# Four stores of the keys to DRAM move from SyncE's queue to ScalarE's queue

## The chip, the cores and the metric

The kernel runs on one core of a Trainium2 chip. The metric is the device time of one execution in microseconds (us). For the kernel before, three runs gave a median of 333.72 us (331.01 to 337.68). One more execution was profiled: it took 333.33 us, of which 331.6 us are the span from its first to its last instruction.

## The reference, cut to what matters

`x` is 16 batches of 256 tokens by 256 features in float32, `cond_512` a conditioning row of 128 numbers for each batch. Four layers are added to `x` in turn:

```
x = x + L0(x, cond)   # keys = modulated_linear(x); each token has 16 heads of 16 numbers;
                      # scores = keys keys^T / 4 among the 16 heads of one token; softmax;
                      # out = scores @ keys; then a second modulated_linear
x = x + L1(x, cond)   # modulated linear 256x256, clipped to +-256
x = x + L2(x, cond)   # modulated down projection to 64, relu, modulated up projection, residual
x = x + L3(x, cond)   # a 256x256 matrix of rank 30 made from cond, and a bias
```

`modulated_linear` scales the weight matrix by a row made from `cond` and normalises it. In L0 query, key and value are the same tensor, the keys. The attention is within a token, over its 16 heads: for each of the 4096 tokens a 16x16 matrix of scores.

## The kernel before, in words

The work is cut into 8 steps of two batches (512 tokens). The step whose keys are being made is called `a`, the step whose attention runs is `s` (one behind), and the step whose layers run, from the output projection of L0 to the result, is `c` (one behind `s`). `steps` (before the engines' programs) gives each engine the same list of calls of its own `body(s, stages)`. The letters say which parts a call has: `X` loads and transposes the input of step s+2, `K` makes the keys of step s+1 (from s = 1 on), `P` prepares them, `B` is the attention of step s, `C` the layers of step s-1. There is no scheduler: each engine does its instructions in the order in which they are written, and semaphores tie them together.

The keys of a step go through these stations:

- TensorE multiplies the transposed input with the modulated weights (`project_keys`, L996). ScalarE evacuates the product in four pieces into `keys` (`keys_evacuate`, L593, semaphore `keys_ev`). Before it overwrites `keys` it waits for the stores of the step before (`st_keys`).
- VectorE and GpSimd split float32 keys into three bfloat16 parts: `part_h` (L738, VectorE), `rest` = keys - part_h (L489, GpSimd), `part_m` (L743) and `part_l` (L748, both VectorE).
- SyncE's `spread` copies the parts into `gram` (L372): twelve copies of 264 KB within the on-chip memory, six of `part_h`, four of `part_m`, two of `part_l`. In `gram` one partition holds one number of a head and one of its parts, so that a single bfloat16 matmul of 98 rows gives float32-like scores (`scores`, L1018). TensorE waits for all twelve copies of a step before its first score of that step.
- SyncE also stores the float32 keys to DRAM in four stores of 128 KB (L355) and loads them back in another layout as `keys_v` (L385, 512 KB). TensorE needs `keys_v` for `values` (L1034), the product with the softmaxed scores. The load waits for all four stores.

The order of SyncE's queue in a call of `body` is: load of `x_in` (L392), then `spread` with two stores, six copies of `part_h`, four of `part_m`, two stores, two copies of `part_l`, the load of `keys_v`, then the four copies `o_t<-o_rows` (L405), which wait until VectorE has evacuated the last attention output (L789), the two rows of gates (L336 and L339), and the store of the result (L413). `o_t` is the input of `project_o` (L1064). SyncE waits for one semaphore at a time, and what is queued behind a wait stays behind it.

ScalarE's order in a call with all stages is: an exponential (L599), `keys_evacuate`, eight copies of the softmaxed scores onto the diagonal blocks `diag` (L610), an exponential, the evacuation of layer 1 (`evacuate_l1`, L618, in two halves), an exponential (L599, chunk 3), a relu (L650), four `diag` copies, an evacuation (L656), four `diag` copies, the evacuations of the next input (L576) and of the result (L666), and an exponential. ScalarE issues no DMA.

Of the kernel before, what the change touches and what calls it, by code (L numbers as in the profile page):

```python
# [29 lines left out]
P = 128  # L30
# [13 lines left out]
def following(s):  # L44
    return Step(s.i + 1, 1 - s.par, s.uses + s.par)
# [6 lines left out]
def wait(eng, sem, count):  # L52

    if count <= 0:
        return
    eng.wait_ge(sem, count)


def cond_resid_kernel(nc, x, cond, ka_w, ka_b, k_w, k_b, oa_w, oa_b, o_w, o_b, w1, b1, la_w, la_b,
# [12 lines left out]
    CH = 4  # L72
# [15 lines left out]
    keys_dram = nc.dram_tensor("keys_dram", (2, 4, H, 2, D, G), F32, kind="Internal").ap()  # L88

    with ExitStack() as ctx:  # L90
        def sb(name, shape, dt=F32):
            return ctx.enter_context(nc.sbuf_tensor(name, shape, dt))

        def sem(name):
            return ctx.enter_context(nc.semaphore(name))
# [26 lines left out]
        keys = sb("keys", [P, KC, T])  # L122
# [47 lines left out]
        def rest_banks(c):  # L170

            return pa if c.i == STEPS - 1 else pc
# [15 lines left out]
        st_keys = [sem(f"st_keys{p}") for p in range(2)]  # L188
# [38 lines left out]
        keys_ev = sem("keys_ev")  # L227
# [65 lines left out]
            body(Step(STEPS, 0, STEPS // 2), "C")  # L293


        @block.sync
        def _(sp):
            def load(dst, src, s):
# [43 lines left out]
            def mask_rows(par):  # L342
                for side in range(2):
                    for t in range(NB):
                        sp.dma_start(gram[96:98, par, side, :, t, 0:N],
                                     mask[96:98, side, N * t:N * (t + 1)].unsqueeze(1).to_broadcast([2, H, N]))\
                            .then_inc(ld_mask[par], 16)

            def spread(a):

                evacuated, read, split, stored = 4 * (a.i + 1), CH * (a.i - 1), a.i + 1, 64 * (a.uses + 1)
                sp.wait_ge(keys_ev, evacuated)

                def store_keys(q):
                    sp.dma_start(keys_dram[a.par, q].rearrange("j t d g -> d (j t) g"),  # L355
                                 keys[:, :, :].rearrange("p b (t q g) -> p (b t) q g", t=2, q=4)[:, :, q, :])\
                        .then_inc(st_keys[a.par], 16)

                start = a.i == 0
                if not start:  # L360
                    store_keys(0)
                    store_keys(1)
                wait(sp, g_mm, read)
                if a.i == 1:
                    sp.wait_ge(su_u, UCH)
                    mask_rows(1)
                for c, done in (("h", h_done), ("m", m_done), ("l", l_done)):
                    sp.wait_ge(done, split)
                    for side, order in enumerate((LEFT_PARTS, RIGHT_PARTS)):
                        for g, o in enumerate(order):  # L370
                            if o == c:
                                sp.dma_start(gram[g:PARTS * D:PARTS, a.par, side], part[c][:, :, :, :])\  # L372
                                    .then_inc(ld_gram[a.par], 16)
                    if c == "m" and not start:
                        store_keys(2)
                        store_keys(3)
                if start:
                    for q in range(4):
                        store_keys(q)

                    sp.wait_ge(su_rows_ev, 3)
                    sp.dma_start(rows_dram, row_sb[0:B, :]).then_inc(st_rows, 16)
                sp.wait_ge(st_keys[a.par], stored)
                wait(sp, av_mm, read)
                sp.dma_start(keys_v[:, a.par, :, :], keys_dram[a.par].rearrange("q j t d g -> (q j t) d g"))\  # L385
                    .then_inc(ld_keys[a.par], 16)
# [172 lines left out]
        def _(act):  # L559
# [52 lines left out]
            def evacuate_l1(c, o):  # L612

                act.wait_ge(c2_mm, 2 * c.i + o + 1)
                for b in range(NB):
                    t = slice(N * b, N * (b + 1))
                    k = 12 + 2 * o + b
                    act.activation(y[:, o, t], rest_banks(c)[:, o, t], ACT.Identity, bias=bias1[:, o:o + 1],  # L618
                                   scale=table_c[:, c.i, k:k + 1]).then_inc(c2_ev, 1)

            def body(s, stages):
                c = preceding(s)
                ends = s.i == STEPS - 1
                if "B" in stages:
                    exponent(s, 1)
                if "K" in stages:
                    keys_evacuate(following(s))
                if "B" in stages:
                    spread_diagonal(s, 0)
                    spread_diagonal(s, 1)  # L630
                    exponent(s, 2)
                if ends:
                    exponent(s, 3)
                if "C" in stages:
                    if c.i == 0:
                        act.wait_ge(su_tab, 7)
                    wait(act, x2_done, 2 * c.i)
                    evacuate_l1(c, 0)
                if ends:
                    spread_diagonal(s, 2)  # L640
                if "C" in stages:
                    evacuate_l1(c, 1)
                if "B" in stages and not ends:
                    exponent(s, 3)
                if ends:
                    spread_diagonal(s, 3)
                if "C" in stages:
                    act.wait_ge(c3_mm, c.i + 1)
                    wait(act, c6_mm, 2 * c.i)
                    act.activation(act2[:, :], rest_banks(c)[:, 1, 0:N], ACT.Relu).then_inc(act_done, 1)  # L650
                if "B" in stages and not ends:
                    spread_diagonal(s, 2)
                if "C" in stages:
                    act.wait_ge(c5_mm, c.i + 1)
                    wait(act, c6_mm, 2 * c.i)
                    act.activation(y3[:, :], rest_banks(c)[:, 0, 0:N], ACT.Identity, bias=table_c[:, c.i, 16:17])\  # L656
                        .then_inc(y3_done, 1)
                if "B" in stages and not ends:
                    spread_diagonal(s, 3)
                if "X" in stages:  # L660
                    x_evacuate(following(following(s)))
                if "C" in stages:
                    wait(act, st_out, 16 * c.i)
                    for n, b in enumerate((1, 0)):
                        act.wait_ge(c6_mm, 2 * c.i + n + 1)
                        act.activation(out_sb[:, 2 * b:2 * b + 2, :].rearrange("p q f -> p (q f)"), rest_banks(c)[:, b, :],  # L666
                                       ACT.Copy).then_inc(out_ev, 1)
                if "S" in stages:
                    exponent(following(s), 0)
# [580 lines left out]
```

## Time and profile before

| | |
|---|---|
| median of 3 runs | 333.72 us (331.01 to 337.68) |
| profiled execution, its own time | 333.33 us |
| its span | 331.6 us |
| TensorE matmul busy | 254.0 us, 77% |
| VectorE busy | 212.1 us, 64% |
| ScalarE busy | 160.3 us, 48% |
| GpSimd busy | 134.7 us, 41% |
| mean granted TensorE clock | 0.875 of full |

[...] A name with q behind it, as SPq or ACTq, is an engine's sequencer, which issues DMAs. [...] The chain of waits starts at the last instruction and follows back what released each step.

### The profile page before, as it was taken

What the parts mean: (1) busy time and instruction counts of PE and PEld (TensorE: products, weight loads), DVE (VectorE), ACT (ScalarE), POOL (GpSimd) and SP (SyncE); (2) the same over time, 40 slices, a digit from 0 to 9 for tenths busy, and PEclk for the clock granted to TensorE, in tenths of its full rate; (3) what the DMA queues carried; (4) which work ended last, traced back from release to release, by engine and by line L of the source; (5) the groups of instructions that cost most, each with busy time, mean ns of one, the idle gap of its engine ahead of it and who ended that gap; (6) DMA issues with size and microseconds to landing.
All of it is one profiled execution on the core that took longest, in us unless ns stands there. A gap on an engine that the chain in (4) does not pass through costs nothing.

```text
span 331.6 us, 9369 instructions
## 1 busy us (share of the span) xinstructions
PE 254.0 (77%) x3981; PEld 195.4 (59%) x3981; DVE 212.1 (64%) x356; ACT 160.3 (48%) x278; POOL 134.7 (41%) x136
## 2 busy tenths in 40 slices
PE   3859963529489869869987998699699686864873
PEld 2716752417268658648856885587488475743642
DVE  0216466944259978957996899589869973861220
ACT  2413327522335856555764758294838443571021
POOL 8420405421761534722751575155527522540210
PEclk9766785755899999997998999799979996979889
DMA  6996986997898267978796879779888956005201
GB/s 168 399 225 157 223 199 149 208 223 139 172 204 236 71 128 196 222 215 199 192 227 177 202 185 242 171 206 234 209 198 194 242 135 142 20 1 83 93 0 63
DMA packets 62120, 57.60 MB, mean 174 GB/s; under 512 B 26768, under 2 KB 47296, under 8 KB 61950
## 3 DMA queue, kind: packets, MB, share of 16 engines
q1 hardware_dynamic: 61822, 56.78, 71.6%
q8 instruction: 31, 0.51, 0.7%
q0 software_dynamic: 256, 0.22, 0.2%
q14 instruction: 11, 0.09, 0.1%
HBM read 17.79 MB, written 8.92 MB: 81 GB/s over the span
## 4 chain that ended last, share of the span: by engine, by line
PE 30%; SPq 26%; DMA 17%; issue 10%; DVE 7%; POOL 5%; ACT 3%; ACTq 0%; POOLq 0%; DVEq 0%
SPq L372 14%; DMA gram<-part_l 12%; PE psum L1064 8%; SPq L299 6%; PE psum L996 6%; PE psum L1018 5%; DMA o_t<-o_rows 3%; DMA up_row<-rows_dram 3%; SPq L405 2%; PE psum L1074 2%; PE psum L1034 2%; SPq L355 2%; ACT diag L610 2%; PE psum L1115 2%; DVE z L760 1%
## 5 line engine op out<-in xcount | busy, mean ns | idle before, releaser
L610 ACT ACTIVATE diag<-z_t 32x512 f32<-32x512 f32 x128 | 80.2, 626 | 23.0 <-DVE z_t L777 20.4
L482 POOL TENSOR_TENSOR z<-z,row_inv 128x512 f32<-128x512 f32 x32 | 35.3, 1104 | 102.5 <-DVE row_inv L770 102.5
L599 ACT ACTIVATE z<-z 128x512 f32<-128x512 f32 x32 | 20.2, 632 | 81.1 <-DVE z L760 81.0
L1018 PE MATMUL psum<-gram 98*32 98x32 bf16 x2048 | 38.3, 245 | 20.3 <-DMA gram<-part_l 12.2
L1034 PE MATMUL psum<-diag,keys_v 128*16 128x128 f32 x1024 | 37.5, 297 | 20.0 <-ACT diag L610 20.0
L1018 PEld LDWEIGHTS psum<-gram 98*32 98x32 bf16 x2048 | 35.1, 158 | 26.8 <-issue 12.4
L1034 PEld LDWEIGHTS psum<-diag,keys_v 128*16 128x16 f32 x1024 | 28.5, 113 | 28.7 <-ACT diag L610 20.0
L1064 PE MATMUL psum<-o_t,w_mod 128*128 128x256 f32 x128 | 33.2, 418 | 10.0 <-DMA o_t<-o_rows 8.8
L996 PE MATMUL psum<-x_t,w_mod 128*128 128x256 f32 x128 | 39.6, 477 | 0.4 <-DVE w_mod L896 0.4
L789 DVE COPY o_rows<-psum 128x512 f32<-128x512 f32 x32 | 33.4, 1043 | 5.3 <-PE psum L1034 4.9
L1064 PEld LDWEIGHTS psum<-o_t,w_mod 128*128 128x128 f32 x128 | 26.7, 212 | 15.8 <-DMA o_t<-o_rows 9.7
L996 PEld LDWEIGHTS psum<-x_t,w_mod 128*128 128x128 f32 x128 | 30.8, 248 | 6.5 <-issue 0.4
L757 DVE TENSOR_REDUCE row_max<-psum 128x16 f32<-128x512 f32 x32 | 21.4, 669 | 18.5 <-PE psum L1018 18.5
L495 POOL TENSOR_TENSOR w_mod<-w_t,table_c 128x1024 f32<-128x1024 f32 x16 | 30.0, 1897 | 4.7 <-DVE x L806 4.7
L1074 PE MATMUL psum<-x,w_mod 128*128 128x256 f32 x128 | 29.8, 386 | 1.0 <-DVE x L797 1.0
L777 DVE STREAM_TRANSPOSE z_t<-z 128x512 f32<-128x512 f32 x32 | 22.5, 702 | 11.1 <-POOL z L482 11.1
L797 DVE SCALAR_TENSOR_TENSOR x<-psum,table_c,x_res 128x256 f32<-128x256 f32 x32 | 14.0, 479 | 22.9 <-PE psum L1064 22.1
L1074 PEld LDWEIGHTS psum<-x,w_mod 128*128 128x128 f32 x128 | 23.7, 190 | 4.9 <-DVE x L797 1.4
L767 DVE TENSOR_REDUCE row_sum<-z 128x16 f32<-128x512 f32 x32 | 21.7, 678 | 5.9 <-ACT z L599 4.9
L618 ACT ACTIVATE y<-psum,bias,table_c 128x256 f32<-128x256 f32 x32 | 16.2, 558 | 15.2 <-PE psum L1074 15.2
L760 DVE TENSOR_TENSOR z<-psum,row_max 128x512 f32<-128x512 f32 x32 | 22.1, 691 | 1.1
L489 POOL TENSOR_TENSOR rest<-keys,part_h 128x1024 f32<-128x1024 f32 x8 | 17.1, 2138 | 10.9 <-DVE part_h L738 10.9
(115 smaller groups left out, 335.6 us busy)
## 6 DMA issues: line engine op xcount, KB each, us to landing
gram<-part_h SPq DMA_DIRECT2D x48, 264.0 KB, 5.6
gram<-part_m SPq DMA_DIRECT2D x32, 264.0 KB, 7.5
gram<-part_l SPq DMA_DIRECT2D x16, 264.0 KB, 6.7
x_in<-in_x_dram SPq DMA_DIRECT2D x8, 512.0 KB, 10.6
keys_dram<-keys SPq DMA_DIRECT2D x32, 128.0 KB, 6.7
keys_v<-keys_dram SPq DMA_DIRECT2D x8, 512.0 KB, 3.5
o_t<-o_rows SPq DMA_DIRECT2D x32, 128.0 KB, 4.3
out_dram<-out_sb SPq DMA_DIRECT2D x8, 512.0 KB, 9.1
```

The source lines that it names most:

```text
L372: sp.dma_start(gram[g:PARTS * D:PARTS, a.par, side], part[c][:, :, :, :])\
L482: pool.tensor_tensor(z[:, b], z[:, b], row_inv[:, b, :].unsqueeze(2).to_broadcast([P, GC, 32]), ALU.mult).then_inc(norm_done, 1)
L495: pool.tensor_tensor(w_mod[n][:, :, :, :], w_t[:, n].unsqueeze(1).to_broadcast([P, NB, KC, F]), styles.unsqueeze(3).to_broadcast([P, NB, K ...
L610: act.activation(diag[r, b, :, r], z_t[r, b], ACT.Copy).then_inc(diag_done, 1)
L760: dve.tensor_tensor(z[:, b], scores, row_max[:, b, :].unsqueeze(2).to_broadcast([P, GC, 32]), ALU.subtract).then_inc(z_done, 1)
L777: dve.transpose(z_t[:, b].rearrange("p g j -> p (g j)"), z[:, b].rearrange("p g j -> p (g j)"))\
L789: dve.tensor_copy(dst, src).then_inc(o_ev, 1)
L996: last = mm(pa[:, o, N * b:N * (b + 1)], w_mod[0][:, b, c, o * P:(o + 1) * P], x_t[:, c, N * b:N * (b + 1)], start=(c == 0), stop=(c == KC ...
L1018: last = mm(psum[32 * q:32 * q + 32, SC + n % 2, 32 * g:32 * g + 32], left[:, :, q * G + grp], right[:, :, q * G + grp], start=True, stop= ...
L1034: last = mm(psum[32 * c:32 * c + D, OB + n % 2, P * r:P * (r + 1)], keys_v[:, s.par, :, c * GC + n * 4 + r], diag[:, n % 2, c * 4 + r, :], ...
L1064: last = mm(rest_banks(c)[:, o, N * b:N * (b + 1)], w_mod[1][:, b, k, o * P:(o + 1) * P], src, start=(k == 0), stop=(k == KC - 1))
L1074: last = mm(rest_banks(c)[:, o, N * b:N * (b + 1)], w_mod[2][:, b, k, o * P:(o + 1) * P], x1[:, k, N * b:N * (b + 1)], start=(k == 0), sto ...
```

## The change

In steps 1 to 7, SyncE no longer stores the keys. ScalarE does, with the same four stores, placed in its program behind the second half of `evacuate_l1`; in the call for s = 0, which has no layers, they stand behind the exponential of chunk 2. Step 0 keeps its stores on SyncE behind its copies. SyncE's wait for `keys_ev` goes from `spread` into `store_keys`, so `part_h` waits for `h_done`, `g_mm`, and nothing else.

```diff
+        def store_keys(eng, a):
+
+            eng.wait_ge(keys_ev, 4 * (a.i + 1))
+            for q in range(4):
+                eng.dma_start(keys_dram[a.par, q].rearrange("j t d g -> d (j t) g"),
+                              keys[:, :, :].rearrange("p b (t q g) -> p (b t) q g", t=2, q=4)[:, :, q, :])\
+                    .then_inc(st_keys[a.par], 16)
...
             def spread(a):
 
-                evacuated, read, split, stored = 4 * (a.i + 1), CH * (a.i - 1), a.i + 1, 64 * (a.uses + 1)
-                sp.wait_ge(keys_ev, evacuated)
-
-                def store_keys(q):
...
+                read, split, stored = CH * (a.i - 1), a.i + 1, 64 * (a.uses + 1)
                 start = a.i == 0
-                if not start:
-                    store_keys(0)
-                    store_keys(1)
                 wait(sp, g_mm, read)
...
-                    if c == "m" and not start:
-                        store_keys(2)
-                        store_keys(3)
                 if start:
-                    for q in range(4):
-                        store_keys(q)
+                    store_keys(sp, a)
...
                 if "C" in stages:
                     evacuate_l1(c, 1)
+                if "P" in stages:
+                    store_keys(act, following(s))
                 if "B" in stages and not ends:
                     exponent(s, 3)
```

SyncE's queue in a step from 2 on, the piece between the load of `x_in` and the load of `keys_v`, before:

```order
L355 DMA keys_dram<-keys 16x32x64 [waits keys_ev]
L355 DMA keys_dram<-keys 16x32x64
L372 DMA gram<-part_h 16x8x1056 [waits h_done,g_mm]
L372 DMA gram<-part_h 16x8x1056 x5
L372 DMA gram<-part_m 16x8x1056 [waits m_done]
L372 DMA gram<-part_m 16x8x1056 x3
L355 DMA keys_dram<-keys 16x32x64 x2
L372 DMA gram<-part_l 16x8x1056 [waits l_done]
L372 DMA gram<-part_l 16x8x1056
```

The same piece after the change:

```order
L371 DMA gram<-part_h 16x8x1056 [waits h_done,g_mm]
L371 DMA gram<-part_h 16x8x1056 x5
L371 DMA gram<-part_m 16x8x1056 [waits m_done]
L371 DMA gram<-part_m 16x8x1056 x3
L371 DMA gram<-part_l 16x8x1056 [waits l_done]
L371 DMA gram<-part_l 16x8x1056
```

The two stores ahead of `part_h` and the two ahead of `part_l` are gone from this queue; the twelve copies stand in a row.

ScalarE's queue from the exponential of chunk 2 (`z<-z`) through layer 1's evacuation (`y<-psum`) to the relu (`act<-psum`) and the first diagonal copy, before:

```order
L599 ACTIVATE z<-z 128x512 [waits z_done]
L618 ACTIVATE y<-psum,bias,table_c 128x256 [waits c2_mm,x2_done]
L618 ACTIVATE y<-psum,bias,table_c 128x256
L618 ACTIVATE y<-psum,bias,table_c 128x256 [waits c2_mm]
L618 ACTIVATE y<-psum,bias,table_c 128x256
L599 ACTIVATE z<-z 128x512 [waits z_done]
L650 ACTIVATE act<-psum 128x256 [waits c6_mm,c3_mm]
L610 ACTIVATE diag<-z_t 32x16x32 [waits av_mm,zt_done]
```

The same piece after the change:

```order
L594 ACTIVATE z<-z 128x512 [waits z_done]
L613 ACTIVATE y<-psum,bias,table_c 128x256 [waits c2_mm,x2_done]
L613 ACTIVATE y<-psum,bias,table_c 128x256
L613 ACTIVATE y<-psum,bias,table_c 128x256 [waits c2_mm]
L613 ACTIVATE y<-psum,bias,table_c 128x256
L300 DMA keys_dram<-keys 16x32x64 [waits keys_ev]
L300 DMA keys_dram<-keys 16x32x64 x3
L594 ACTIVATE z<-z 128x512 [waits z_done]
L647 ACTIVATE act<-psum 128x256 [waits c6_mm,c3_mm]
L605 ACTIVATE diag<-z_t 32x16x32 [waits av_mm,zt_done]
```

Four DMA issues now stand between layer 1's evacuation and the exponential of chunk 3.

## Rows read from the trace of the kernel before

**Rows 1.** Chain of waits on the page: share of the span by line.

```profile
SPq L372 14%; DMA gram<-part_l 12%; PE psum L1064 8%; SPq L299 6%; PE psum L996 6%; PE psum L1018 5%; DMA o_t<-o_rows 3%; DMA up_row<-rows_dram 3%; SPq L405 2%; PE psum L1074 2%; PE psum L1034 2%; SPq L355 2%; ACT diag L610 2%; PE psum L1115 2%; DVE z L760 1%
```

**Rows 2.** Timeline of SyncE's queue in one step: start, duration in us, issues.

```profile
183.12 0.87 SPq L339 DMA_DIRECT2D up_row<-rows_dram  x1
...
187.27 2.98 SPq L355 DMA_DIRECT2D keys_dram<-keys  x2
190.34 6.07 SPq L372 DMA_DIRECT2D gram<-part_h  x6
196.46 3.46 SPq L372 DMA_DIRECT2D gram<-part_m  x4
199.96 1.42 SPq L355 DMA_DIRECT2D keys_dram<-keys  x2
201.43 2.05 SPq L372 DMA_DIRECT2D gram<-part_l  x2
208.61 0.33 SPq L385 DMA_DIRECT2D keys_v<-keys_dram  x1
208.99 3.97 SPq L405 DMA_DIRECT2D o_t<-o_rows  x4
```

**Rows 3.** Timeline of the engines in the same step; idle time before, and releaser, in brackets.

```profile
185.27 1.98 ACT L593 ACTIVATE keys<-psum,biases,table_a 128x256 f32<-128x256 f32 x4
187.27 0.77 DVE L738 CAST part_h<-keys 128x1024 bf16<-128x1024 f32 x1 [0.91 <-ACT keys L593]
192.39 1.22 DVE L748 TENSOR_TENSOR part_l<-rest,part_m 128x1024 bf16<-128x1024 f32 x1
192.87 1.47 POOL L506 TENSOR_TENSOR w_down<-down_sb,down_row 128x128 f32<-128x128 f32 x2 [2.59 <-DMA up_row<-rows_dram]
...
207.43 1.02 DVE L789 COPY o_rows<-psum 128x512 f32<-128x512 f32 x1
210.12 2.33 PE L1018 MATMUL psum<-gram 98*32 98x32 bf16 x128 [2.79 <-DMA gram<-part_l]
212.38 4.72 PE L996 MATMUL psum<-x_t,w_mod 128*128 128x256 f32 x16
216.93 3.62 PE L1064 MATMUL psum<-o_t,w_mod 128*128 128x256 f32 x16
```

**Rows 4.** Timeline of SyncE's queue, first two stores of the last step that has them.

```profile
248.66 1.39 SPq L355 DMA_DIRECT2D keys_dram<-keys  x2
```

**Rows 5.** Windows of the same step: busy times, granted clock, DMA share, GB/s.

```profile
189.00:193.00 4.00, 4.00 (x77) 3.31 (x77) 3.83 (x7) 3.69 (x7) 1.41 (x2) 1.00 0.46 112
...
195.00:209.00 14.00, 11.11 (x220) 8.15 (x212) 12.90 (x20) 8.70 (x16) 8.53 (x8) 1.00 1.04 229
```

**Rows 6.** Timeline of ScalarE in the same step, where the stores will stand.

```profile
194.50 1.03 ACT L618 ACTIVATE y<-psum,bias,table_c 128x256 f32<-128x256 f32 x2 [0.45 <-PE psum L1074]
199.31 0.63 ACT L599 ACTIVATE z<-z 128x512 f32<-128x512 f32 x1 [3.79 <-DVE z L760]
```

**Rows 7.** Line L355, all stores: issue duration in ns (min/median/max), first and last start.

```profile
L355 SPq DMA_DIRECT2D keys_dram<-keys x32: 567/740/2537, 37.4 to 260.6; - x32
```

**Rows 8.** Timeline of SyncE's queue, the four stores of step 0 in a row.

```profile
37.45 4.49 SPq L355 DMA_DIRECT2D keys_dram<-keys  x4
```

**Rows 9.** DMA issues: engine, count, KB each, median us from issue to landing.

```profile
o_t<-o_rows SPq DMA_DIRECT2D x32, 128.0 KB, 4.3
...
gram<-in_L_cond_W_dec_dram SPq DMA_DIRECT2D x1, 3855.0 KB, 16.2
...
up_rows<-n_L_cond_up_project_dram POOLq DMA_DIRECT2D x2, 64.0 KB, 10.3
```

**Rows 10.** Timeline of the first call (s = 0), from the copies of part_l on.

```profile
67.40 1.29 SPq L372 DMA_DIRECT2D gram<-part_l  x2
73.58 0.35 SPq L385 DMA_DIRECT2D keys_v<-keys_dram  x1
...
81.47 0.21 POOL L539 TENSOR_TENSOR table_c<-ybias,b_dec_c 128x8 f32<-128x8 f32 x1 [13.44 <-DMA ybias<-u_dram]
```

More of the change, by code:

```diff
@@ L349, in spread @@
             def spread(a):
-                evacuated, read, split, stored = 4 * (a.i + 1), CH * (a.i - 1), a.i + 1, 64 * (a.uses + 1)
-                sp.wait_ge(keys_ev, evacuated)
-                def store_keys(q):
-                    sp.dma_start(keys_dram[a.par, q].rearrange("j t d g -> d (j t) g"),
-                                 keys[:, :, :].rearrange("p b (t q g) -> p (b t) q g", t=2, q=4)[:, :, q, :])\
-                        .then_inc(st_keys[a.par], 16)
+                read, split, stored = CH * (a.i - 1), a.i + 1, 64 * (a.uses + 1)
                 start = a.i == 0
-                if not start:
-                    store_keys(0)
-                    store_keys(1)
                 wait(sp, g_mm, read)
```

## The prediction, made before the changed kernel ran

> **What bounds the kernel now.** The chain of waits, by line [rows 1], is led by SyncE's copies into `gram` (14% of the span in issuing them, 12% in the landing of the last), ahead of every matmul line. So the next view is the timeline of one step, SyncE's queue [rows 2] beside the engines [rows 3]. It is to be read as two loops, each a little over 30 us long.
>
> The keys' loop: the keys are evacuated at 187.25 (185.27 + 1.98), the two stores are issued until 190.25, the twelve copies and two more stores until 203.48, the last copy lets TensorE go at 210.12 after 2.79 us of idling, two chunks of scores take 2.3 us, and `project_keys` (212.38, 4.72 us) makes the next keys. The output's loop: `project_o` starts at 216.93, behind `project_keys`, and needs `o_t`; its four copies are issued at 208.99 to 212.96, and with a median of 4.3 us to landing [rows 9] the last is there at about 217.3. So while TensorE visibly waits for `gram` alone, the other loop has next to no slack. That is the reading on which the size of my forecast rests: a gain in the first loop is worth only what the second also gives.
>
> The windows [rows 5] say what the transfers do meanwhile. From 189 to 193 us the DMA share is 0.46, from 195 to 209 it is 1.04 at 229 GB/s. The copies are held up at their start, and then the DMA engines are the limit.
>
> **The change part by part.**
>
> *Two stores ahead of `part_h` go.* `part_h` is ready at 188.04 (187.27 + 0.77) and its first copy is issued at 190.34 [rows 2, 3]: 2.3 us earlier from now on. The pair of stores takes 2.98 us here and 1.39 us in the last of the steps [rows 2, 4], where only 0.7 us are to be had. I cost this at 2.3 us less in each of steps 3 to 6 and 0.7 in step 7; steps 1 and 2 belong to the start, below.
>
> *Two stores ahead of `part_l` go.* They took 1.42 us of issuing. The queue is then ahead of the DMA engines anyway (share 1.04), so by itself this gives 0. `part_l` exists at 193.61 [rows 3]; twelve copies issued every 0.65 us from 188.04 on reach it at 194.5, so the split is not late next.
>
> *The four stores come back from ScalarE.* ScalarE ends layer 1's evacuation at 195.53 and would issue them at once [rows 6], in the middle of the saturated stretch. The pair that used the half-idle stretch now takes 256 KB of the full one: at 229 GB/s 1.1 us. The other pair was there already: 0. Net in the landing of `gram`: 2.3 - 1.1 = 1.2 us earlier in steps 3 to 6, and 0.7 - 1.1 = 0.4 us later in step 7.
>
> [...]
>
> *What of it counts.* The output's loop gives up only what holds `o_t`: 208.61 less the evacuation's end at 208.45 (207.43 + 1.02), and whatever a less crowded end of the stretch saves. I bound a step's gain by 0 below and 1.2 above and take the middle, 0.6, since neither loop's row is nearer; in five steps, 3 to 7, that is 3.0 us.
>
> *ScalarE's four issues.* No ScalarE row shows one. SyncE's rows bound it: 0.57 us at least, 0.74 in the middle, 2.54 at most [rows 7]. I take 0.74 with 0.04 between, 3.1 us for four, since ScalarE's queue is empty at that point. They lie in its idle time of 3.79 us before the exponential of chunk 3 [rows 6], so the cost is 0 and 0.7 us of cover is left. Behind the four stand that exponential, the relu and eight diagonal copies on which `values`, and with it `o_t`, wait: from 0.95 us each on, all excess is paid in full in the output's loop.
>
> *The first call.* Here GpSimd waits 13.44 us for what SyncE issues behind `keys_v`, and `keys_v` waits for the stores from 68.69 to 73.58 [rows 10]. The stores were ahead of the two copies of `part_l`; from ScalarE's queue they share the DMA engines with copies from the whole row. If they end behind these, 528 KB at 229 GB/s is 2.3 us later; if they land first, SyncE gets up to 4.9 us back. The nearest row for a second queue is `up_rows`: 64 KB on GpSimd's queue took 10.3 us beside the 3,855 KB load that took 16.2 [rows 9], so a second queue is not served first. I take 1.2 us later.
>
> **The sum**: -3.0 + 1.2 = -1.8 us. Against the profiled execution's own 333.33 us that is 331.5. The median of the runs is 0.4 us higher, so I predict **332 us**.
>
> **The rivals.**
>
> *Faster: the stores land early.* If ScalarE's packets are through in the stretch's first half, SyncE's wait ahead of `keys_v` is gone, `keys_v` is loaded before `o_t` is ready, and both loops lose 1.6 us (1.2, and 0.4 between 208.61 and the first `o_t`) in five steps, 8.0, and the first call gains 3: 333.5 - 11 = 322.5 us. For it: SyncE idles 5.1 us in the rows before 208.61. Against it: the row of `up_rows`, and a share of 1.04. Chance 0.15.
>
> *Slower: ScalarE is held.* The mechanism is the issue time of the four stores in the saturated stretch. SyncE's pairs there took up to 2.98 us, and four stores of step 0 in a row took 4.49 [rows 8]. At 1.5 us each four take 6.0, 2.2 more than the idle time, in six steps 13 us; with 3 us gained, 333.5 + 10 = 344 us. It decides from 0.95 us each on. At SyncE's maximum, 10.2 us, it would be 6.4 us a step and 372 us, which I leave out, since ScalarE's queue starts empty. [...] Chance 0.13.
>
> *Slower: the stores land late.* They lie behind the copies, `keys_v` and, behind it in the same queue, `o_t` wait for them. If they land with the last copy, 210.1 instead of 208.6, `o_t` comes 1.5 us later, less the 0.2 of slack, in five steps 6.5, and 2.3 in the first call: 333.5 + 8.8 = 342 us. Against it: keys that come earlier pull their stores earlier too, which gives most of it back. Chance 0.12.
>
> [...] Chance 0.22.
>
> **How the numbers follow.** The forecast has 0.38. Under 2% of 333.7 us, 6.7 us, a measurement of this kernel can hardly be told from no change. Faster by more than that, under 327.0, are the first rival and a sliver of the forecast with a full 1.2 us per step: 0.18. Slower, over 340.4, are the two slower rivals, of which some part ends below: 0.19. Within is the rest, 0.63. The range has to hold 8 in 10: it goes from 325, which takes in the forecast's upper bound (1.2 us in five steps is 6, and a first call at its best), to 343, which takes in late stores, and leaves out most of the fast rival and of the held ScalarE.
>
> **What would show it.** In the timeline of a middle step, the first copy of `part_h` about 0.1 us behind the cast of `part_h`, not 2.3; the DMA share over 0.7 in the four microseconds behind it; the landing of the last `part_l` 21 to 22 us behind the end of the keys' evacuation, against 22.9 (210.12 - 187.25); four issues on ScalarE's queue in 3 to 4 us; the idle time before the exponential of chunk 3 down from 3.8 to under 1, and TensorE waiting for `o_t` at `project_o`, which it does not now in that step. The forecast is wrong if an issue takes ScalarE over 1 us, if `keys_v` is issued much before or after the last attention output, or if the time from one `project_keys` to the next falls by more than 1.2 us a step or grows.

## The result

The changed kernel is slower: 345.04 us (median of 4 runs, 341.27 to 348.63) against 333.75 us before (median of 4, the three of the table above and one more), a ratio of 1.033 (95% interval 1.019 to 1.047). The forecast was 332 us, within what counts as no change, with a range of 325 to 343. The profiled execution has a span of 344.2 us, 12.6 more than before. Here and below, ratios and their intervals leave disturbed executions out and medians do not, so that the two can differ by a per cent or more: two of four executions remain for the changed kernel with `keys_v` behind the gates, four of ten each for its partner with all stores on SyncE and for the kernel with `up_row` in two DMAs, and the profile of this last one, of a disturbed execution, is read for its waits and transfers and not for its time.

First the chain of waits on the page of the kernel after, share of the span by line:

```profile
PE psum L1061 12%; DMA o_t<-o_rows 10%; DMA keys_dram<-keys 8%; PE psum L1071 7%; ACTq L300 7%; SPq L308 5%; SPq L400 5%; PE psum L1031 3%; PE psum L1015 3%; DMA gram<-part_l 3%; SPq L371 2%; ACT diag L605 2%; DVE o_rows L786 2%; PE psum L1112 2%; ACT y L613 2%
```

Beside [rows 1]: the copies into `gram` fell from 14% and 12% to 2% and 3%. So what the change aimed at no longer leads the chain. In their place stand the landing of `o_t` (3% to 10%), the landing of the stores and ScalarE's issuing of them (`ACTq L300`). The chain now runs through the output's loop.

The page's groups for `project_o` and the scores, before (busy us, mean ns, idle time before them and what ended it):

```profile
L1018 PE MATMUL psum<-gram 98*32 98x32 bf16 x2048 | 38.3, 245 | 20.3 <-DMA gram<-part_l 12.2
L1064 PE MATMUL psum<-o_t,w_mod 128*128 128x256 f32 x128 | 33.2, 418 | 10.0 <-DMA o_t<-o_rows 8.8
```

and after:

```profile
L1061 PE MATMUL psum<-o_t,w_mod 128*128 128x256 f32 x128 | 39.9, 481 | 20.4 <-DMA o_t<-o_rows 19.1
L1015 PE MATMUL psum<-gram 98*32 98x32 bf16 x2048 | 38.3, 245 | 10.5 <-DMA gram<-part_l 5.0
```

TensorE's wait for `gram` gave up 7.2 us and its wait for `o_t` took 10.3. And the same 128 matmuls of `project_o` were busy 6.7 us longer (33.2 to 39.9), though they read and write the same amount of data; the last section shows the clock at which they ran.

SyncE's queue and the engines in the step that answers to [rows 2, 3], timeline of after (start, duration, what; idle time before in brackets):

```profile
187.53 1.02 ACT L588 ACTIVATE keys<-psum,biases,table_a 128x256 f32<-128x256 f32 x2 [0.23 <-PE psum L993]
189.35 5.61 SPq L371 DMA_DIRECT2D gram<-part_h  x6
195.01 4.10 SPq L371 DMA_DIRECT2D gram<-part_m  x4
...
199.15 1.62 SPq L371 DMA_DIRECT2D gram<-part_l  x2
...
211.42 1.01 DVE L786 COPY o_rows<-psum 128x512 f32<-128x512 f32 x1
...
212.40 2.30 PE L1015 MATMUL psum<-gram 98*32 98x32 bf16 x128 [1.08 <-DMA gram<-part_l]
212.97 0.34 SPq L380 DMA_DIRECT2D keys_v<-keys_dram  x1
213.35 4.96 SPq L400 DMA_DIRECT2D o_t<-o_rows  x4
...
222.24 5.41 PE L1061 MATMUL psum<-o_t,w_mod 128*128 128x256 f32 x16 [3.89 <-DMA o_t<-o_rows]
```

The first copy goes out 0.8 us behind the keys (188.55), 0.1 us behind `part_h`, as predicted. The last copy is issued at 200.77, 12.2 us behind the keys, against 16.2 before. But the scores start 23.85 us behind the keys; before it was 22.87. Four microseconds of issuing were saved and the landing is 1.0 us later. And `project_o`, which followed `project_keys` at once in [rows 3], now waits 3.89 us for `o_t`.

ScalarE in the same step, timeline of after; it answers to [rows 6]:

```profile
196.94 0.54 ACTq L300 DMA_DIRECT2D keys_dram<-keys  x1
...
197.52 5.73 ACTq L300 DMA_DIRECT2D keys_dram<-keys  x3
...
200.48 0.69 DVE L757 TENSOR_TENSOR z<-psum,row_max 128x512 f32<-128x512 f32 x1
...
203.30 0.63 ACT L594 ACTIVATE z<-z 128x512 f32<-128x512 f32 x1 [5.33 <-issue]
```

VectorE has the input of the exponential ready at 201.17. ScalarE is issuing stores until 203.25. The exponential starts 2.1 us behind its input, and the view says of the idle time before it "issue", where [rows 6] said VectorE.

How often, from the waits of after and the durations of line L300:

```profile
ACT z L594 <- issue: 31.1, 6, 5.6
...
L300 ACTq DMA_DIRECT2D keys_dram<-keys x28: 543/984/3987, 56.9 to 266.3; - x28
```

Six exponentials begin with such a wait: one in the first call (4.1 us) and those of the last five steps that have stores (5.2 to 5.6 us each, of which about 3.8 were idle before too). The longest issue is 3.99 us; in the last five steps it is the fourth store each time.

### The profile page after: what moved, and what is told of

The parts are those of the page before. It is cut to its first block, busy times and chain, and to the rows that moved or that the text cites. A ratio compares the mean times of both kernels' runs of the same rounds, so it can differ in the third digit from the quotient of the medians.

```text
span 344.2 us, 9369 instructions
## 1 busy us (share of the span) xinstructions
PE 259.3 (75%) x3981; PEld 198.9 (58%) x3981; DVE 210.0 (61%) x356; ACT 160.0 (46%) x278; POOL 131.9 (38%) x136
## 4 chain that ended last, share of the span: by engine, by line
PE 32%; DMA 20%; SPq 15%; issue 8%; DVE 7%; ACTq 7%; ACT 5%; POOL 4%; POOLq 0%; DVEq 0%
PE psum L1061 12%; DMA o_t<-o_rows 10%; DMA keys_dram<-keys 8%; PE psum L1071 7%; ACTq L300 7%; SPq L308 5%; SPq L400 5%; PE psum L1031 3%; PE psum L1015 3%; DMA gram<-part_l 3%; SPq L371 2%; ACT diag L605 2%; DVE o_rows L786 2%; PE psum L1112 2%; ACT y L613 2%
## 5 line engine op out<-in xcount | busy, mean ns | idle before, releaser
L1061 PE MATMUL psum<-o_t,w_mod 128*128 128x256 f32 x128 | 39.9, 481 | 20.4 <-DMA o_t<-o_rows 19.1
L1031 PE MATMUL psum<-diag,keys_v 128*16 128x128 f32 x1024 | 38.7, 301 | 21.0 <-ACT diag L605 20.3
L1061 PEld LDWEIGHTS psum<-o_t,w_mod 128*128 128x128 f32 x128 | 30.9, 247 | 30.0 <-DMA o_t<-o_rows 21.7
L993 PE MATMUL psum<-x_t,w_mod 128*128 128x256 f32 x128 | 36.3, 446 | 0.0
L993 PEld LDWEIGHTS psum<-x_t,w_mod 128*128 128x128 f32 x128 | 28.5, 229 | 5.2
L501 POOL TENSOR_TENSOR w_down<-down_sb,down_row 128x128 f32<-128x128 f32 x16 | 8.6, 555 | 48.2 <-DMA up_row<-rows_dram 48.2
## 6 DMA issues: line engine op xcount, KB each, us to landing
x_in<-in_x_dram SPq DMA_DIRECT2D x8, 512.0 KB, 10.3
```

What stands on the lines that cost most here:

```text
L993: last = mm(pa[:, o, N * b:N * (b + 1)], w_mod[0][:, b, c, o * P:(o + 1) * P], x_t[:, c, N * b:N * (b + 1)], start=(c == 0), stop=(c == KC ...
L1031: last = mm(psum[32 * c:32 * c + D, OB + n % 2, P * r:P * (r + 1)], keys_v[:, s.par, :, c * GC + n * 4 + r], diag[:, n % 2, c * 4 + r, :], ...
L1061: last = mm(rest_banks(c)[:, o, N * b:N * (b + 1)], w_mod[1][:, b, k, o * P:(o + 1) * P], src, start=(k == 0), stop=(k == KC - 1))
```

## The experiments

Two causes are at hand, and I set them against each other, each in the terms of the step above. **H**: ScalarE is held by its four issues, and all behind them comes late. **L**: the stores land late, and on SyncE's queue `keys_v` and then `o_t` wait for them. Ratios are to the kernel before on the same chip. A third candidate can be set aside from the waits alone: GpSimd waited 48.2 us for `up_row` in the changed kernel, against 31.8 before, but TensorE waited only once and for 0.8 us for the gate products that GpSimd makes with it, and the kernel with two stores on ScalarE, the second below, had 42.5 us of that wait and was no slower than before.

**All four stores on SyncE, behind the copies (no hold, late stores).**

```diff
+                store_keys(sp, a)
                 if start:
-                    store_keys(sp, a)
-
...
-                if "P" in stages:
-                    store_keys(act, following(s))
```

> All four stores of steps 1 to 7 stay on SyncE, in one row behind the two copies of part_l; ScalarE issues nothing. Theory H (ScalarE is held: its four issues take 6.3 us in an idle time of 3.8): the hold is gone, the twelve copies still stand in a row, so 330 to 335 us, idle time before the exponential of chunk 3 back to about 4 us. Theory L (the stores land late and hold keys_v and o_t): they are now behind all copies in one queue and land later still, 340 to 346 us, with keys_v issued 24 us or more behind the end of the keys' evacuation.

Measured: 344.94 us, ratio 1.041 (1.035 to 1.047). ScalarE issues nothing, and the loss is all there. Timeline of its SyncE queue in one step, behind the copies:

```profile
169.47 9.41 SPq L300 DMA_DIRECT2D keys_dram<-keys  x4
182.64 0.34 SPq L379 DMA_DIRECT2D keys_v<-keys_dram  x1
183.03 4.39 SPq L399 DMA_DIRECT2D o_t<-o_rows  x4
```

Four stores behind twelve copies take 9.41 us to issue, and `keys_v` goes out 26.4 us behind the end of the keys' evacuation (156.27), 21.4 before [rows 2, 3]. `o_t` goes out 2.2 us behind the last attention output. So the loss comes without any hold of ScalarE. It does not follow that late stores are the cause in the changed kernel.

**Two stores on ScalarE, two on SyncE ahead of part_l.**

```diff
+                    if c == "m" and not start:
+                        store_keys(sp, a, (2, 3))
...
-                    store_keys(act, following(s))
+                    store_keys(act, following(s), (0, 1))
```

> ScalarE issues the first two stores at the changed kernel's place, SyncE the other two ahead of part_l as before. Theory H: two issues take 0.54 + 1.0 us and fit in ScalarE's idle time, so nothing is held: 328 to 334 us. Theory L: the pair on ScalarE shares the DMA engines with the copies and lands about as late as all four did (24 us behind the keys' evacuation): 338 to 344 us.

Measured: 332.43 us, ratio 0.992 (0.988 to 0.996), the first version that beats the kernel before, by 0.8%. Timeline of ScalarE and SyncE in one step:

```profile
224.60 0.56 ACTq L300 DMA_DIRECT2D keys_dram<-keys  x1
...
225.19 0.99 ACTq L300 DMA_DIRECT2D keys_dram<-keys  x1
226.37 4.46 SPq L300 DMA_DIRECT2D keys_dram<-keys  x2
228.84 0.63 ACT L596 ACTIVATE z<-z 128x512 f32<-128x512 f32 x1 [3.22 <-DVE z L759]
...
238.80 0.33 SPq L382 DMA_DIRECT2D keys_v<-keys_dram  x1
```

Two issues fit ahead of the exponential, which waits for VectorE again, as H said; and the stores landed earlier than L's figure of 24: `keys_v` went out at 238.80, 21.4 us behind the end of the keys' evacuation (217.36). In the step before, the one that answers to [rows 2, 3], it was 22.3, against 21.4 there and 24.4 in the changed kernel. In the calls s = 1 to 6 `o_t` always went out within 0.1 us of the last attention output. So this kernel is free of both causes at once and does not separate them.

**Three on ScalarE, the fourth SyncE's last.**

```diff
+                store_keys(sp, a, range(4) if start else (3,))
                 if start:
-                    store_keys(sp, a)
...
-                    store_keys(act, following(s))
+                    store_keys(act, following(s), (0, 1, 2))
```

> ScalarE issues three stores, the fourth is SyncE's last issue behind part_l. Theory H: the fourth issue, 3.7 us, was the hold; three take 2.5 us and fit: 331 to 335 us, the exponential of chunk 3 starts when VectorE releases it. Theory L: the last store lands no earlier than before: 340 to 345 us. If the hold is not the fourth store but any issue beside SyncE's, the third takes over 2 us.

Measured: 344.45 us, ratio 1.037 (1.033 to 1.041). Timeline of one step:

```profile
199.32 2.25 ACTq L300 DMA_DIRECT2D keys_dram<-keys  x2
...
203.31 0.63 ACT L594 ACTIVATE z<-z 128x512 f32<-128x512 f32 x1 [3.56 <-DVE z L757]
...
211.43 1.01 DVE L786 COPY o_rows<-psum 128x512 f32<-128x512 f32 x1
214.08 0.34 SPq L380 DMA_DIRECT2D keys_v<-keys_dram  x1
214.46 4.79 SPq L400 DMA_DIRECT2D o_t<-o_rows  x4
```

The hold is gone, as H said, and the time stays, as L said: `o_t` goes out 2.0 us behind the last attention output (212.44). In the changed kernel it was 0.9 us, since the hold made that output itself late: the hold had covered a part of the stores' lateness. But what `o_t` visibly waited for the stores in the five calls s = 2 to 6 is 4.0 us here, 2.0 in the changed kernel and 1.8 before, far less than the loss. The same trace has `project_o` at 5.1 to 5.4 us instead of 3.7 in three of those calls, each time behind a wait for `o_t`, and one idle time of TensorE of 2.5 us for which it names no releaser. How much of the loss each of these makes was not measured.

**Half the bytes per store.** From step 2 on each of ScalarE's stores keeps the index `t` at 0, so it moves 64 KB in half the rows, and this kernel leaves out half of the keys' values.

```diff
-        def store_keys(eng, a):
+        def store_keys(eng, a, ts=2):
...
-                eng.dma_start(keys_dram[a.par, q].rearrange("j t d g -> d (j t) g"),
-                              keys[:, :, :].rearrange("p b (t q g) -> p (b t) q g", t=2, q=4)[:, :, q, :])\
+                eng.dma_start(keys_dram[a.par, q][:, 0:ts].rearrange("j t d g -> d j t g"),
+                              keys[:, :, :].rearrange("p b (t q g) -> p b t q g", t=2, q=4)[:, :, 0:ts, q, :])\
...
-                    store_keys(act, following(s))
+                    store_keys(act, following(s), 2 if s.i == 0 else 1)
```

> Leaves out half of the keys' values: from step 2 on each of ScalarE's four stores moves only the first half of each batch's tokens of its quarter (64 KB, half the rows), so half of keys_v is stale. Four issues as in the changed kernel. If the fourth issue waits for room in ScalarE's DMA queue, which counts what is outstanding, it takes under 1 us now, four take about 2.6 us, and the time is 330 to 334 us. If each issue has a price of its own or waits for SyncE's issues, four still take 5 to 6 us, and the time stays at 340 to 345 us.

Measured: 333.2 us, ratio 1.005 (0.998 to 1.011). Timeline of ScalarE in one step:

```profile
192.25 0.54 ACTq L300 DMA_DIRECT2D keys_dram<-keys  x1
...
192.83 3.00 ACTq L300 DMA_DIRECT2D keys_dram<-keys  x3
196.71 0.63 ACT L594 ACTIVATE z<-z 128x512 f32<-128x512 f32 x1 [3.44 <-DVE z L757]
```

The same four issues take 3.6 us (192.25 to 195.83), not 6.3 (196.94 to 203.25), and none of the 24 small ones over 1.27. So the long fourth issue is not a fixed price: it took 3.6 to 4.0 us with 384 KB ahead of it on this queue, and 0.65 to 1.0 us with 192 KB. That agrees with the expectation's wait for room in the queue, but no run shows what the issue waited for. Whether bytes, rows or packets count was not separated, and the first two sets that ScalarE stored in the changed kernel had no long fourth issue (1.4 and 0.8 us) behind the same 384 KB. It is not SyncE's issuing alone: in the changed kernel SyncE had ended at 200.77 and ScalarE's issue went on until 203.25. On SyncE's own queue, behind its twelve copies, single stores took up to 4.6 us in the first experiment. The time says less, since the smaller stores also landed earlier (`keys_v` went out 21.9 us behind the keys in this step), which takes L away together with H.

**keys_v behind the gates: the stores may land late at no cost.** In four kernels SyncE's wait for the stores and the load of `keys_v` go from `spread` to behind `load_gates`, for steps 1 to 7:

```diff
                     load_gates(s)
+                if "P" in stages:
+                    load_values(following(s))
```

With the changed kernel (hold, no late stores on the path):

> The changed kernel, with the load of keys_v of steps 1 to 7 moved on SyncE's queue from ahead of o_t to behind the two gate rows. The wait for the stores no longer holds o_t; ScalarE still issues four stores. Theory H (the hold of ScalarE makes the loss): the hold stays, 340 to 345 us. Theory L (late stores hold o_t): the wait is out of the output's loop, 331 to 337 us. If both have a part, about 338 us, with the time from the start of project_o to the exponential of chunk 3 still 15 us against 13.3 before.

Measured: 347.68 us (4 runs, 338.86 to 354.29), ratio 1.027 (1.014 to 1.039). The timeline of ScalarE in one step:

```profile
197.50 7.05 ACTq L300 DMA_DIRECT2D keys_dram<-keys  x3
...
204.59 0.63 ACT L602 ACTIVATE z<-z 128x512 f32<-128x512 f32 x1 [6.65 <-issue]
```

In the calls s = 1 to 6 `o_t` now goes out with the last attention output, and the loss stays: the hold is enough for 2.7%.

With the kernel that has all stores on SyncE behind the copies (neither):

> All four stores on SyncE behind part_l (no store on ScalarE), and the load of keys_v behind the gate rows. Theory L: the 4% loss of the same kernel with keys_v ahead of o_t goes, 325 to 334 us. If the loss comes from the copies themselves (twelve in a row keep the output's transfers or up_row waiting), 338 to 345 us stay.

Measured: 337.51 us, ratio 1.000 (0.995 to 1.006). Its own partner with `keys_v` ahead of `o_t` was at 1.041. The four kernels make a table:

| ratio to before | stores may hold `o_t` | `keys_v` behind the gates |
|---|---|---|
| four stores on ScalarE (hold) | 1.033 | 1.027 |
| four stores on SyncE, last (no hold) | 1.041 | 1.000 |

Three of the four have the loss: either cause is enough by itself, and the two do not add up, since they delay the same thing: the next `project_o`. One reservation: with `keys_v` moved, the gate rows go out ahead of it too, and GpSimd's wait for `up_row` fell from 52.9 us to 31.7 between the lower two, so the right column takes away somewhat more than the wait ahead of `o_t`.

The lower right has twelve copies in a row and neither cause against it, and gains nothing. Its copies did not land earlier: in the step that answers to [rows 3] the scores, released by the last copy, start 23.4 us behind the keys' evacuation, 22.9 before. TensorE's wait for `gram` (in total, times, longest) is no shorter than the 12.2 us before either:

```profile
PE psum L1020 <- DMA gram<-part_l: 13.8, 6, 3.1
```

With the kernel before, as a base:

> The kernel before with the load of keys_v behind the gate rows, nothing else. In the steady steps the wait for the stores ended 0.0 to 0.5 us behind the last attention output, so little is to be had there; the start gains what the decoder's loads waited behind keys_v (up to 5 us). 326 to 332 us. It is the base for the two kernels beside it.

Measured: 332.12 us, ratio 0.998 (0.995 to 1.002). The waits of SyncE for the stores fall from 36.7 us to 1.8 us, and nothing comes of it.

With two stores on ScalarE:

> Two stores on ScalarE, two on SyncE ahead of part_l, and the load of keys_v behind the gate rows. If the output's loop (project_o to o_t to the next project_o) sets the period and neither of its two causes of delay is there, a step takes 30 to 30.5 us and the time is 325 to 331 us; the same kernel with keys_v ahead of o_t stood at 0.992 of before. If the keys' loop sets it instead, keys_v's place gives nothing and 0.99 stays.

Measured: 331.32 us, ratio 0.991 (0.986 to 0.995), the same as with `keys_v` ahead, so its place gives nothing there, as the second half of the expectation had it.

**up_row in two DMAs.**

```diff
-                sp.dma_start(up_row[:, :, :].rearrange("p a f -> p (a f)"),
-                             gates.unsqueeze(1).to_broadcast([NB, HID, 2 * F])).then_inc(ld_gate, 16)
+                for b in range(NB):
+                    sp.dma_start(up_row[HID * b:HID * (b + 1), :, :].rearrange("p a f -> p (a f)"),
+                                 gates[b:b + 1, :].to_broadcast([HID, 2 * F])).then_inc(ld_gate, 16)
...
-                pool.wait_ge(ld_gate, 32 * (c.i + 1))
+                pool.wait_ge(ld_gate, 48 * (c.i + 1))
```

> The kernel before with up_row's load cut into two DMAs, one per batch, whose outermost dimension is 64 partitions. Theory E (up_row runs on two of the 16 DMA engines, and these two reach the copies last and set gram's landing): up_row lands in 3 to 6 us instead of 8 to 10, GpSimd's waits for it (31.8 us) fall under 15, the DMA share of 189 to 193 rises over 0.7, gram lands 2 us or more earlier after the keys' evacuation, and the time is 320 to 329 us. Theory N (the share of 0.46 there comes from the stores' slow issue alone): up_row and gram land as before, 331 to 335 us.

Measured: 336.32 us, ratio 0.997 (0.990 to 1.003). Waits of GpSimd and of TensorE:

```profile
PE psum L1065 <- DMA o_t<-o_rows: 18.4, 7, 4.0
POOL w_down L507 <- DMA up_row<-rows_dram: 15.0, 2, 11.5
PE psum L1019 <- DMA gram<-part_l: 5.1, 2, 4.6
```

Its window over the stretch of [rows 5]:

```profile
189.00:193.00 4.00, 4.00 (x78) 3.35 (x77) 2.72 (x6) 2.18 (x5) 3.92 (x7) 1.00 1.05 321
```

Before, GpSimd waited for `up_row` 31.8 us in 7 steps; now 15.0 in 2, and each half of it landed in a median of 3.6 us. So it was slow as one load with the two batches outermost. For the two of 16 engines in Theory E there is an estimate from the rows: its 256 KB, from the issue at 183.12 to GpSimd's start at 192.87 [rows 2, 3], went at 27 GB/s, and a sixteenth of the 229 GB/s of [rows 5] is 14 GB/s. On which engines it ran no run shows. The DMA share, which is the profile's mean busy share of the DMA engines and reads somewhat over 1 here, rose from 0.46 to 1.05, with two stores still ahead of `part_h`. TensorE's wait for `gram` fell from 12.2 to 5.1 and its wait for `o_t` rose from 8.8 to 18.4. In the step that answers to [rows 3] the scores start 22.0 us behind the keys' evacuation instead of 22.9, less than the 2 us that Theory E had. The keys' loop became somewhat shorter, and the time did not move: the expected 320 to 329 us were wrong, since the output's loop gave nothing.

With the two stores on ScalarE and `keys_v` behind the gates besides:

> The kernel beside it with up_row's load cut in two DMAs. If up_row's lateness still holds the output's loop (through GpSimd's gate products) or the copies, 3 to 6 us less than the kernel beside it; if the output's loop is bound by its own chain alone, the same within 2 us.

Measured: 331.35 us, ratio 0.991 (0.986 to 0.996): the same as without. GpSimd's wait for `up_row` is 15.4 us here, against 42.5 with two stores on ScalarE alone, and it gave nothing.

**Two of the four copies of o_t from ScalarE**, which shortens the output's loop alone:

```diff
-                    for t in range(CH):
+                    for t in range(2):
...
+                if "B" in stages:
+                    act.wait_ge(o_ev, CH * (s.i + 1))
+                    for t in range(2, CH):
+                        act.dma_start(o_t[:, :, t].rearrange("p k x g -> p k (x g)"),
+                                      o_rows[32 * t:32 * t + D].rearrange("p h x g -> p h (x g)")).then_inc(ld_o, 16)
```

> The kernel before with two of the four copies o_t<-o_rows issued by ScalarE, behind its last evacuations, where it idles about 4 us. This shortens nothing but the output's loop: 1.3 us less between the last attention output and the landing of o_t. If both loops stand at the same length, as the before trace says (o_t lands 0.0 to 0.7 us ahead of project_o), the keys' loop holds and the time falls by 0.3 us a step at most: 329 to 334 us. If the output's loop alone sets the period, 323 to 328 us.

Measured: 334.19 us, ratio 1.000 (0.996 to 1.004). The mirror of the experiment above. Its waits:

```profile
PE psum L1023 <- DMA gram<-part_l: 13.4, 6, 4.0
...
PE psum L1069 <- DMA o_t<-o_rows: 10.5, 2, 8.8
```

In the middle steps TensorE waits for `gram` only; the two waits for `o_t` are outside them. One of 8.8 us near the end, where the copies stand behind ScalarE's last evacuations, was 4.0 us before. So this kernel also lost some 5 us at its end, and its ratio is not the worth of a shorter output's loop alone: in the four steps ahead of that, from 153.70 to 274.39 against 155.12 to 277.89, it was 2.1 us faster, 0.5 a step. That is near the 0.3 us a step that were expected at most while the keys' loop holds.

**All four together.**

> All four: two stores on ScalarE and two on SyncE ahead of part_l, keys_v behind the gate rows, up_row in two DMAs, two of the o_t copies on ScalarE. Both loops are shortened, so if the two-loop reading holds this is the first kernel that is clearly faster: 314 to 324 us. If it stays over 328 us, a third chain holds the period.

Measured: 329.96 us, ratio 0.986 (0.979 to 0.992), the fastest of the versions: 1.4% under before. It falls short of the expected 314 to 324 us, and TensorE waits for both, 11.9 us for `o_t` in 5 steps and 8.1 us for `gram` in 3. By its own expectation a time over 328 us means a third chain. The split copies bring new costs: three exponentials (8.8 us idle ahead of them) start only behind ScalarE's issues of `o_t`, and the wait for `o_t` near the end is 6.0 us against 4.0 before. Whether these are the third chain was not tested, and what holds it stays open.

## Why the prediction was wrong

*The reading of two loops held, as far as it was tested.* Shortening the keys' loop alone (`up_row` cut in two) gave 0.997, with TensorE's wait going over from `gram` to `o_t`; shortening the output's loop alone left the wait at `gram`. Shortening both gave 0.986 and not the 314 to 324 us that two loops alone would have given, so they are not the whole account. The statement that the output's loop has next to no slack was right: in four middle steps `o_t` landed 0.2 to 0.7 us ahead of `project_o`. What I did not draw from it is the other side: a delay put on that loop has nothing to cover it, and the change puts two on it.

*"I take 0.74 with 0.04 between, 3.1 us for four, since ScalarE's queue is empty at that point."* This is the first term that failed. Measured in the step shown: 6.3 us from 196.94 to 203.25, 2.5 us more than the 3.8 us of cover. The median single issue, 0.98 us, lay already over the limit of 0.95 that the rival named. The row that was nearest was there: the four stores of step 0 in a row took 4.49 us [rows 8], and I used it for the rival alone. In the last five steps that have stores three of them took 0.54 to 1.2 us each and the fourth 3.6 to 4.0. The rival "ScalarE is held" gave 344 us by a hold of 2.2 us in six steps, with a chance of 0.13. Its mechanism was there, five exponentials starting 1.5 to 2.1 us late and one in the first call, and the time was 345; that the figure fits so well is partly luck, since the loss has other parts too, as below.

*"Keys that come earlier pull their stores earlier too, which gives most of it back."* This is the second term that failed. The keys' copies went out earlier, yet the last store landed 24.4 us behind the keys' evacuation in the step shown, when `keys_v` went out, and not 21.4 as before; in two of four middle steps this was the last thing that `o_t` waited for, as below. The chance of 0.12 for late stores was too low. All four stores on SyncE's queue behind the copies cost 4.1%, and 0.0% once `keys_v` is behind the gates.

*"Net in the landing of `gram`: 1.2 us earlier."* Measured 1.0 us later in the step shown (23.85 against 22.87), with a first copy 2.3 us nearer to the keys. The window of after over the first stretch of [rows 5]:

```profile
189.00:193.00 4.00, 4.00 (x76) 3.36 (x77) 2.65 (x7) 2.89 (x6) 2.14 (x1) 1.00 0.96 286
```

The share in that stretch rose from 0.46 to 0.96, as I had asked for, and the copies still did not land earlier. With `up_row` cut in two, the share rose as well, to 1.05, GpSimd's wait for it halved (31.8 to 15.0 us) and TensorE's wait for `gram` fell by 7.1 us, with the two stores still ahead of `part_h`. So "the copies are held up at their start" by the two stores was not what kept `gram` late. What did is not shown. By the estimate at that experiment `up_row` went at about two sixteenths of the full rate, so what carries it may come last to the copies, and filling the rest early was then worth nothing; but no view shows single engines, and for `gram`'s landing in the changed kernel this was argued and not measured. Nor does a run show the 0 that I took as the lower end of a step's gain, or the 333.5 us to which the chance of 0.22 belongs: the four steps timed below lost 2.6 us each, and the time was 345.04 us. The sum had a slip of its own besides: it took 0.6 us of gain in step 7 as well, for which its own terms gave 0.4 us of loss.

*The first call.* I expected 1.2 us later; it came earlier. Timeline of after, answering to [rows 10]:

```profile
56.91 4.71 ACTq L300 DMA_DIRECT2D keys_dram<-keys  x4
...
66.90 0.35 SPq L380 DMA_DIRECT2D keys_v<-keys_dram  x1
...
77.55 0.21 POOL L534 TENSOR_TENSOR table_c<-ybias,b_dec_c 128x8 f32<-128x8 f32 x1 [9.41 <-DMA ybias<-u_dram]
```

Here the stores landed early, as in the fast rival: `keys_v` goes out at 66.90, 6.7 us earlier, and GpSimd's first decoder step starts 3.9 us earlier. So the stores on the second queue did not land late in this call, against the row of `up_rows` that I had leaned on.

*Where the 12.6 us are.* The chain in order of time gives the starts of `project_o` (start, us, what). Before:

```profile
123.54 3.72 PE psum L1064 x16
...
247.58 3.47 PE psum L1064 x16
```

and after:

```profile
121.08 6.78 PE psum L1061 x16
...
167.28 13.46 DMA keys_dram<-keys
...
188.36 3.72 PE psum L1061 x16
...
199.55 13.41 DMA keys_dram<-keys
...
222.24 5.41 PE psum L1061 x16
...
255.33 3.72 PE psum L1061 x16
```

Up to the second `project_o` the change gains 2.5 us. In the four steps from there it loses 10.2 (134.25 against 124.04), 2.6 a step; the rest of the loss comes behind 255.33.

The timelines split the four steps. From the start of `project_o` to the end of the last attention output they took 22.4, 22.9, 22.4 and 22.8 us before, and 27.7, 24.2, 24.1 and 25.9 after: 11.3 us more, of which 1.1 came back between that output and the next `project_o`. Of the 11.3, `project_o` itself is 5.0: its 16 matmuls took 6.78, 3.72, 3.72 and 5.41 us where they had taken 3.6 to 3.7. Another 1.5 us, in the fourth step, is idle time of TensorE behind ScalarE's relu for which the trace names no releaser. The 4.8 us that are left, 1.2 a step, I put down to the held exponential, which starts 2.1, 1.7, 2.1 and 1.5 us behind its input; TensorE had other work for a part of that.

Nor does the hold end last in each step. In the first and the fourth the chain goes through ScalarE's four issues to what stands behind them in its program. In the second and the third, the one shown above, it goes from ScalarE's third store through 13.4 us to its landing (the two lines with `keys_dram`), and from there to `keys_v` and `o_t`, which went out 1.0 and 0.9 us behind the last attention output. So H and L are both at work in the changed kernel. Take away L's part and H is still enough for 2.7%; the slow `project_o` and the idle time without a releaser are parts of the loss that neither rival had in its sum.

## What to carry to other kernels

Where two loops of a pipeline have the same length, taking work off one gains next to nothing, and what is put on the other is lost: the best split of the stores gained 0.8% here, the change as it stood lost 3.3%. Look for the wait that is not in the profile because the data came just in time, here 0.2 to 0.7 us ahead. ScalarE's idle gap of about 3.8 us was cover for two issues of 0.56 and 0.99 us and not for four of 6.3 us together, though the median of one was 0.98; so size such a gap against the longest run of such issues that the trace shows, not against the median of one. And before a transfer is moved behind others, ask which load waits for its landing and what is queued behind that load.

## What the runs showed of the hardware

In the changed kernel an issue on ScalarE's queue took 0.54 us at least and 3.99 at most. In each of the last five steps with stores, three stores of 128 KB (512 rows of 256 bytes each) went in 0.54 to 1.2 us each and the fourth in 3.6 to 4.0; with 64 KB stores no issue took over 1.27 us. Behind such a row of issues, which ended at 203.25, ScalarE's exponential began at 203.30, though its input had been there since 201.17.

TensorE's granted clock added to the loss. Windows of after over two `project_o`, with waits for `o_t` ahead of them of 0.87 and 3.89 us (one behind a wait of 2.73 us ran at 1.00 too, one behind a wait of 3.04 us at a mean of 0.54 and took 6.78 us); the columns are those of [rows 5], and the granted clock is the number ahead of the DMA share:

```profile
188.40:192.00 3.60, 3.60 (x16) 2.92 (x16) 2.19 (x4) 2.54 (x5) 2.26 (x2) 1.00 0.96 300
...
222.30:227.60 5.30, 5.30 (x20) 4.07 (x20) 1.49 (x3) 1.17 (x3) 1.29 (x1) 0.68 0.95 242
```

The first ran at a granted clock of 1.00; the second has a mean of 0.68, with 0.50 from 223 to 226, and its 16 matmuls take 5.41 us instead of 3.72. Before, it was the scores and `project_keys` behind the wait for `gram` of 2.79 us that ran in part at 0.50, from 212 to 214, and `project_o` followed at 1.00, from 216.9 to 220.6. The window of before over the scores and `project_keys` of [rows 3]:

```profile
212.00:217.00 5.00, 5.00 (x46) 4.24 (x36) 4.12 (x8) 1.79 (x4) 1.05 (x1) 0.76 0.84 158
```

The sums of the groups show the exchange: `project_o` went from 33.2 to 39.9 us and `project_keys` from 39.6 to 36.3. So the low clock lay on the scores and `project_keys` in the step of the kernel before, and on `project_o` in that of the changed one. What sets it is not shown: behind the wait of 2.73 us the clock was 1.00, behind that of 2.79 us 0.76 in the mean.
